# Second attention layer: probabilities transposed behind the query projection, evacuated later, with the sums of squares in the other transposition bank

## The edit

PE: the two transpositions of unit v move from before the query projection to behind it. ACT: the evacuation of the high part moves from before that of the queries to behind the exponential. DVE: the low part moves from before the queries' low part to behind the reciprocal. The four sums of squares go to `t_bank[s % 2]` instead of `t_bank[1 - s % 2]`, and wait for the low part of the unit before (v - 1) in place of v; the transpositions wait for the variance of the slot before.

```diff
 # attn1_pe
                 pe.wait_ge(L.sq_done, k + 1)
-                wait(pe, L.t_lo, g * SLOTS + s)
+                wait(pe, L.t_lo, g * SLOTS + s - 1)
                 wait(pe, L.ssq_var, k - 1)
                 for i in range(4):
-                    mm = pe.matmul(t_bank[1 - s % 2][:, 256 + i:257 + i], sq[:, i * P:(i + 1) * P], ones[:, :],
+                    mm = pe.matmul(t_bank[s % 2][:, 256 + i:257 + i], sq[:, i * P:(i + 1) * P], ones[:, :],
                                    start=True, stop=True)
...
-                if exists(v, UNITS):                      # stood between scores and query projection
-                    pe.wait_ge(L.pn_ready, v + 1)
-                    wait(pe, L.t_lo, v - 1)
-                    wait(pe, L.ssq_var, k - 1, UNITS)
-                    for qt in range(2):
-                        mm = pe.transpose(t_bank[1 - par][:, qt * P:(qt + 1) * P], ...)
-                    mm.then_inc(L.t_mm, 1)
...
+                if exists(v, UNITS):                      # now behind the query projection, before vw
+                    pe.wait_ge(L.pn_ready, v + 1)
+                    wait(pe, L.t_lo, v - 1)
+                    wait(pe, L.ssq_var, k, UNITS)
+                    for qt in range(2):
+                        mm = pe.transpose(t_bank[1 - par][:, qt * P:(qt + 1) * P], ...)
+                    mm.then_inc(L.t_mm, 1)
 # attn1_act: from behind the copy of the scores to behind the exponential
-                if exists(v, UNITS):
-                    act.wait_ge(L.t_mm, v + 1)
-                    wait(act, L.d_mm, u - 4 if sv % 2 == 0 else u - 5)
-                    act.copy(pT1[0][...], t_bank[1 - par][:, 0:256]).then_inc(L.t_hi, 1)
...
                     act.activation(pn1[:, par, :, :], sc1[:, par, :, :], ACT.Exp).then_inc(L.exp_done, 1)
+                if exists(v, UNITS):                      # the same four lines
 # attn1_dve: from behind the scores' last step to behind the reciprocal
-                if exists(v, UNITS):
-                    dve.wait_ge(L.t_hi, v + 1)
-                    dve.tensor_tensor(lo, t_bank[1 - par][:, 0:256], hi.bitcast(F32), ALU.subtract).then_inc(L.t_lo, 1)
...
                     dve.reciprocal(rs[:, par, :], sm[:, par, :]).then_inc(L.rs_ready, 1)
+                if exists(v, UNITS):                      # the same lines
 # query_var
-                    dve.tensor_scalar(rq_var[:, s % 2, :], t_bank[1 - s % 2][:, 256:260], ...)
+                    dve.tensor_scalar(rq_var[:, s % 2, :], t_bank[s % 2][:, 256:260], ...)
```

More of the change, by code:

```diff
@@ L878, in slot @@
                     mm.then_inc(L.s_mm, 1)
-                if exists(v, UNITS):
-                    pe.wait_ge(L.pn_ready, v + 1)
-                    wait(pe, L.t_lo, v - 1)
-                    wait(pe, L.ssq_var, k - 1, UNITS)
-                    for qt in range(2):
-                        mm = pe.transpose(t_bank[1 - par][:, qt * P:(qt + 1) * P],
-                                          pn1[:, 1 - par, 2 * qt:2 * qt + 2, :].rearrange("p h k -> p (h k)"),
-                                          ident[:, :])
-                    mm.then_inc(L.t_mm, 1)
                 if s % 4 == 0:
@@ L925, in slot @@
                         query_sums(g, k - 1, s - 1)
+                if exists(v, UNITS):
[3 more added lines that the diff above has]
+                    for qt in range(2):
+                        mm = pe.transpose(t_bank[1 - par][:, qt * P:(qt + 1) * P],
+                                          pn1[:, 1 - par, 2 * qt:2 * qt + 2, :].rearrange("p h k -> p (h k)"),
+                                          ident[:, :])
+                    mm.then_inc(L.t_mm, 1)
                 if exists(w, UNITS):
@@ L974, in slot @@
                         .then_inc(L.s_low, 1)
-                if exists(v, UNITS):
-                    sv = (s - 1) % SLOTS
-                    act.wait_ge(L.t_mm, v + 1)
-                    wait(act, L.d_mm, u - 4 if sv % 2 == 0 else u - 5)
-                    act.copy(pT1[0][:, sv // 2 % 2, sv % 2, :], t_bank[1 - par][:, 0:256]).then_inc(L.t_hi, 1)
                 if s % 4 == 0:
@@ L1014, in slot @@
                     act.activation(pn1[:, par, :, :], sc1[:, par, :, :], ACT.Exp).then_inc(L.exp_done, 1)
+                if exists(v, UNITS):
+                    sv = (s - 1) % SLOTS
+                    act.wait_ge(L.t_mm, v + 1)
+                    wait(act, L.d_mm, u - 4 if sv % 2 == 0 else u - 5)
+                    act.copy(pT1[0][:, sv // 2 % 2, sv % 2, :], t_bank[1 - par][:, 0:256]).then_inc(L.t_hi, 1)
                 if s >= 4 and exists(g + 1, GROUPS):
@@ L1038, in query_var @@
                     wait(dve, L.rq_ready, k - 1)
-                    dve.tensor_scalar(rq_var[:, s % 2, :], t_bank[1 - s % 2][:, 256:260], 1.0 / HD, L.eps, ALU.mult,
+                    dve.tensor_scalar(rq_var[:, s % 2, :], t_bank[s % 2][:, 256:260], 1.0 / HD, L.eps, ALU.mult,
                                       ALU.add).then_inc(L.ssq_var, 1)
@@ L1067, in slot @@
                         .then_inc(L.nb_ready, 1)
-                if exists(v, UNITS):
-                    sv = (s - 1) % SLOTS
-                    dve.wait_ge(L.t_hi, v + 1)
-                    hi, lo = [x[:, sv // 2 % 2, sv % 2, :] for x in pT1]
-                    dve.tensor_tensor(lo, t_bank[1 - par][:, 0:256], hi.bitcast(F32), ALU.subtract).then_inc(L.t_lo, 1)
                 if s % 4 == 0:
@@ L1107, in slot @@
                     dve.reciprocal(rs[:, par, :], sm[:, par, :]).then_inc(L.rs_ready, 1)
+                if exists(v, UNITS):
+                    sv = (s - 1) % SLOTS
+                    dve.wait_ge(L.t_hi, v + 1)
+                    hi, lo = [x[:, sv // 2 % 2, sv % 2, :] for x in pT1]
+                    dve.tensor_tensor(lo, t_bank[1 - par][:, 0:256], hi.bitcast(F32), ALU.subtract).then_inc(L.t_lo, 1)
                 if exists(w, UNITS):
```

## The computation

```
x = x + tanh(g_xattn[0]) * cross_attention_0(layernorm(x), ctx + latents)
x = x + tanh(g_ffn[0])   * top8_expert_mix(layernorm(x))
x = x + tanh(g_xattn[1]) * cross_attention_1(layernorm(x), ctx)      # the layer changed here
x = x + tanh(g_ffn[1])   * mxfp4_linear(layernorm(x))

# cross_attention_1, x: 4 x 256 x 512, ctx: 4 x 64 x 512, 32 heads of 128
q = rmsnorm(x @ Wq.T) ; k = rmsnorm(ctx @ Wk.T) ; v = ctx @ Wv.T
p = softmax(q k^T / sqrt(128) + mask)       # 64 keys
out = (p v, heads joined) @ Wo.T
```

## Where the time went without the edit

| | |
|---|---|
| time, median of 3 | 1622.43 us (1615.57 to 1625.14) |
| span of the profiled execution | 1612.9 us |
| mean granted clock of PE, whole span | 0.948 |
| PE busy, 1200 to 1300 us | 95.04 of 100 us, granted clock 0.94 |
| DVE busy, 1200 to 1300 us | 93.33 of 100 us |
| ACT busy, 1200 to 1300 us | 43.07 of 100 us |
| POOL busy, 1200 to 1300 us | 50.23 of 100 us |

### Profiler output for the unedited kernel

The page is one execution under the profiler, slowest core; times in us unless marked ns, Lnnn a source line. Parts: engine busy times, 40 slices in busy tenths (PEclk is TensorE's granted clock), DMA queues, the critical chain, the costliest instruction groups (busy, mean ns, idle before and its releaser), DMA issues.

```text
span 1612.9 us, 26954 instructions
## 1 busy us (share of the span) xinstructions
PE 1461.8 (91%) x8198; PEld 1236.7 (77%) x8200; DVE 1118.4 (69%) x2389; ACT 716.0 (44%) x1849; POOL 828.9 (51%) x975
## 2 busy tenths in 40 slices
PE   6899999999999999999998657999999999999836
PEld 5788888888888888888886525777878787787722
DVE  5455555555555555655555595889999999999887
ACT  2454555555545555555454213444444444344410
POOL 5475564753755647537534272545455554544223
PEclk9999999999999999999999978899999999999975
DMA  3010100100101001002000110111020111101001
GB/s 113 8 53 14 34 27 7 46 20 0 52 13 33 26 7 46 20 0 65 13 1 1 46 40 26 34 34 47 26 59 33 33 41 31 53 25 33 1 0 52
DMA packets 27381, 48.69 MB, mean 30 GB/s; under 512 B 3841, under 2 KB 3969, under 8 KB 27330
## 3 DMA queue, kind: packets, MB, share of 16 engines
q1 hardware_dynamic: 27330, 48.06, 9.6%
HBM read 45.95 MB, written 2.10 MB: 30 GB/s over the span
## 4 chain that ended last, share of the span: by engine, by line
PE 62%; DVE 15%; issue 11%; POOL 5%; ACT 5%; DMA 1%; DVEq 0%; POOLq 0%; ACTq 0%; SPq 0%
PE q_bank L274 7%; PE q_bank L275 7%; PE q_bank L276 7%; PE d_bank L274 5%; PE d_bank L276 5%; PE d_bank L275 5%; PE t_bank L448 4%; PE o_bank L485 3%; PE s_bank L274 2%; PE o_bank L276 2%; PE o_bank L274 2%; PE o_bank L275 2%; PE s_bank L276 2%; PE s_bank L275 2%; ACT vw_hi L1026 2%
## 5 line engine op out<-in xcount | busy, mean ns | idle before, releaser
L392 POOL TENSOR_TENSOR probs<-probs,rs 128x256 f32<-128x256 f32 (+1 forms) x192 | 194.5, 1042 | 353.1 <-DVE rs L730 353.1
L591 ACT ACTIVATE probs<-s_bank,nb,rq 128x320 f32<-128x320 f32 x256 | 156.6, 618 | 149.0 <-DVE nb L687 148.9
L274 PE MATMUL q_bank<-xT_lo,wq_hi 128*128 128x512 f32 x480 | 207.7, 433 | 3.4 <-DVE vc_both L755 2.6
L275 PE MATMUL q_bank<-xT_hi,wq_lo 128*128 128x512 f32 x480 | 197.1, 411 | 0.0
L276 PE MATMUL q_bank<-xT_hi,wq_hi 128*128 128x512 f32 x480 | 195.7, 408 | 0.0
L291 POOL TENSOR_TENSOR rq<-rq_var,mhalf 128x4 f32<-128x4 f32 x128 | 130.3, 1018 | 86.7 <-DVE rq_var L1039 80.1
L601 ACT CAST pT_hi<-t_bank 128x512 fp32r<-128x512 f32 x192 | 107.4, 594 | 61.4 <-PE t_bank L448 61.4
L696 DVE TENSOR_TENSOR pT_lo<-t_bank,pT_hi 128x512 fp32r<-128x512 f32 x192 | 125.6, 681 | 12.4 <-ACT pT_hi L601 12.4
L833 POOL TENSOR_TENSOR pn<-pn,rs 128x256 f32<-128x256 f32 x64 | 39.3, 614 | 184.1 <-DVE rs L1107 184.1
L705 DVE TENSOR_TENSOR qT_lo<-q_bank,qT_hi 128x512 fp32r<-128x512 f32 x60 | 41.5, 692 | 114.9 <-ACT sq L622 114.9
L448 PE MATMUL t_bank<-ident,probs 128*128 128x128 f32 x768 | 106.7, 275 | 13.9 <-POOL probs L392 8.6
(11 more groups left out here) (280 smaller groups left out, 4278.7 us busy)
## 6 DMA issues: line engine op xcount, KB each, us to landing
raw_a<-in_wq SPq DMA_DIRECT2D x64, 256.0 KB, 2.6
raw_a<-in_wkv SPq DMA_DIRECT2D x32, 256.0 KB, 2.7
raw_o<-in_wo SPq DMA_DIRECT2D x32, 256.0 KB, 2.7
raw_o<-in_wo SPq DMA_DIRECT2D x8, 512.0 KB, 3.9
raw_a<-in_wo SPq DMA_DIRECT2D x8, 512.0 KB, 3.5
xs<-in_x SPq DMA_DIRECT2D x8, 256.0 KB, 5.0
out<-xs SPq DMA_DIRECT2D x8, 256.0 KB, 2.0
rows_in<-in_fw SPq DMA_DIRECT2D x1, 1024.0 KB, 5.9
```

The lines of the kernel that those rows point to most:

```text
L274: pe.matmul(dst, lhs[0], rhs[1], start=start, stop=False)
L275: pe.matmul(dst, lhs[1], rhs[0], start=False, stop=False)
L392: return pool.tensor_tensor(dst, src, r.unsqueeze(2).to_broadcast([P, 4, n]), ALU.mult)
L591: act.activation(probs[:, par, j, 0:320], s_bank[j % 2][:, 0:320], ACT.Exp, bias=nb[:, par, j:j + 1], scale=rq[:, head, tile:tile + 1], ac ...
```

## Timing with the edit

The edit hardly moved the run time (+0.32%).

| | kernel before | changed kernel |
|---|---|---|
| time, median of 20 runs | 1615.0 us | 1620.92 us |
| lowest to highest | 1609.52 to 1628.44 us | 1617.26 to 1625.06 us |
| ratio, 95% interval | | 1.0032, 1.0017 to 1.0046 |
| span of the profiled execution | 1612.9 us | 1619.7 us |
| mean granted clock of PE, whole span | 0.948 | 0.943 |

The kernel before was timed again beside the changed one; its median of 20 runs, 1615.0 us, is the base from here on.

A forecast was written before the change was run, and what follows sets the result against it. The prediction took DVE to set the second layer's pace. A loss of 21 us on ACT less about 3 us for PE's earlier start made 18 us, forecast 1640 us, with 1618 to 1653 us holding it 8 times in 10.

The forecast's parts named there:

- The loss: Second layer, ACT between exponential and vw_hi: moved evacuation delays vw_lo 0.33 us a slot on average, 21 us over 64.
- The gain: Second layer, PE: its earlier start gives back about 3 us.
- within 0.5%: Outcome case for the whole kernel: time within 0.5% of the kernel before, given a chance of 0.20.
- That DVE sets the pace and its wait for vw_hi is where the change acts: Second layer: DVE busy 93 of 100 us, its one sizeable named wait being for vw_hi, 11.7 us in 24 waits.
- DVE hardly waits for what PE makes: Second layer, 1100 to 1500 us: DVE waits 1.0 us in all for the squares, so PE's freed wait counts little.
- the transpositions' own place: PE, second layer: moving the transpositions puts them 0.2 us later or earlier, counted as little.
- The strongest way to the other side: Where squares release the exponential, freed PE advances ACT's chain over 0.37 us: about 8 us less, 1614 us.

## Looking back

### Why the prediction had the direction and missed the size

The main cause: the change is the sum of a loss on ACT and a gain on PE, and the loss is the larger. With ACT's evacuation of the transposed probabilities put before the exponential and everything else as changed, the kernel took 1607.88 us, so its place behind the exponential costs 1620.92 - 1607.88 = 13 us (8 to 19 us from the ends of both intervals). That kernel took 0.9949 of the kernel before (1616.04 us), so TensorE's new order with the sums in the other bank gives back 8 us, the slower end of the layer already taken off. The difference, about 5 us, is the measured 0.3% (1615.0 to 1620.92 us, ratio 1.0032, 1.0017 to 1.0046).

The prediction added a loss of 21 us and a gain of 3 us to 18 us on top of 1622.43 us. The direction and the mechanism of the loss came out; both terms were mis-sized, and both to the same side, 21 in place of 13 and 3 in place of 8. Another 7 us of the distance from 1640 to 1620.92 us lie in the base, a median of three that 20 runs put at 1615.0 us. The outcome is one of "within 0.5%", to which the prediction gave 0.20.

(A group of four heads passes in eight slots, 0 to 7; vw_hi and vw_lo are the high and low part of the product of values and output weights, written by ACT and then DVE; the squares are those of the queries, made by ACT from what PE has projected.)

- **That DVE sets the pace and its wait for vw_hi is where the change acts: right.** The prediction read this from DVE's busy 93 of 100 us and from 11.7 us of named waits. The wait rose to 18.8 us in the same 400 us, from 24 to 41 times, and with the evacuation out of the chain it fell to 9.4 us in 18.
- **The loss, forecast as 0.33 us a slot and 21 us over 64 slots: the mechanism holds, the size was 13 us by the medians.** In the two traces the layer is 8.0 us shorter with the evacuation before the exponential (1.3 us in the first group, 5.9 us in the six behind it, 0.8 us in the last); what makes up the rest of the 13 us no trace shows. Two things made it smaller than forecast. The evacuation was priced at its duration, 0.377 us; but ACT starts the next operation 0.25 us after this one's start (1253.40 and 1253.65), though it lasts 0.35 us. The rows that the prediction used show the same for the exponential: it lasts 0.42 us, and vw_hi starts 0.32 us after it (1239.05 and 1239.37). The Trainium skill says, in "ScalarE: Activation LUTs", section "What ACT_TABLE_LOAD costs", that back-to-back ACTIVATEs overlap by about 93 ns; this trace agrees with 0.10 us, behind the exponential as behind the evacuation (a CAST in the trace). And some slots had slack: slot by slot the evacuation before the exponential takes 0.10, 0.26, 0.26, 0.24, 0.26, 0.27 and 0.25 us off slots 0 to 6, and adds 0.67 us to slot 7, where the exponential waits for the squares: they end 1.27 us behind DVE's last step there, in the changed kernel 0.36 us, and the evacuation stands behind them.
- **The gain, forecast as 3 us: it was 8 us by the medians (5 to 11 by the interval).** The step that failed here is that DVE hardly waits for what PE makes, taken from DVE's named wait for the squares, 1.0 us. It failed in two ways. First, this wait was read from 1100 to 1500 us, which leaves out the layer's first group. There, from 1011 to 1083 us, the waits of the kernel before (total us, times, longest) show:

```profile
DVE qT_lo L1099 <- ACT sq L1010: 6.3, 3, 3.6
```

  In the changed kernel 1.3 us of this wait are left. This group took 71.0 us before, 67.0 us in the changed kernel, and 65.7 us with the evacuation before the exponential; its slot 3 alone went from 11.4 to 7.9 and 7.7 us.

  Second, DVE's wait for vw_hi hides such waits: vw_hi follows the exponential, and the exponential follows the squares on ACT. In slot 6 of the kernel before, the exponential started 1.09 us after DVE had released it. Its cause is visible one slot earlier, as the timeline of the kernel before shows:

```profile
1196.84 1.02 PE L855 MATMUL t_bank<-ones,sq 128*128 128x1 f32 x8 [2.30 <-issue]
...
1206.67 0.64 ACT L1010 ACTIVATE sq<-q_bank 128x512 f32<-128x512 f32 x1
...
1207.15 0.45 ACT L1014 ACTIVATE pn<-sc 128x256 f32<-128x256 f32 x1
```

  DVE's last step on the scores ends at 1206.06 there. PE stood 2.30 us before the sums, for the low part that DVE wrote at 1196.74 (the profile names no releaser; the sums start 0.10 us behind it); the work behind them came later by that, and part of it ran at the lower clock (granted 0.82 from 1195.0 to 1201.2 us, 0.88 from there to 1206.0), above all the product for vT that only slot 6 has in front of its projection: its matmuls took 415 to 425 ns each on average from 1100 to 1500 us, and take 278 to 292 ns in the changed kernel. So the squares came 1.25 us after DVE's step, and the slot was longer for it. The change takes this wait away: slot 6 went from 10.72 to 9.92 us, and to 9.67 us with the evacuation before the exponential.

  In the traces slot 7 takes this second part back: with the evacuation before the exponential it is 1.35 us longer than before (7.79 to 9.14), slot 6 1.05 us shorter, and groups 1 to 6 together are as long as before (410.2 and 409.6 us). What these two executions keep of the gain is the 5.3 us of group 0, less 4.0 us in the drain, the stretch behind the layer's last unit. They lie 2.9 us apart and the medians 8 us; where the rest of the 8 us lies stays open.
- **What PE's gain was set against was not foreseen.** PE, freed there, runs on to the next thing that DVE owes it. This is the changed kernel's timeline at the beginning of slot 7:

```profile
1204.73 0.33 PE L274 MATMUL o_bank<-wkv_lo,cT_hi 128*128 128x128 f32 x1 [1.69 <-DVE vT_lo L1088]
...
1206.61 0.73 PE L274 MATMUL q_bank<-xT_lo,wq_hi 128*128 128x512 f32 x1
```

  PE waits 1.69 us for vT_lo, and the first matmuls of the projection behind take 0.63 to 0.73 us each in place of 0.40, so that the projection shown lasts 4.1 us in place of 3.0. Slot 7 went from 7.79 to 8.47 us: to 8.05 us in four of six groups, the one shown among them, which is little more than the evacuation's 0.25 us, and to 9.3 us in the two where the projection took 5.1 and 5.2 us. In the drain the last three products of the layer ran at the lower clock, 2.9 in place of 1.6 us each, 4 us in all; in six traces this drain took 15.2 us whenever the transpositions stand behind the projection, and 11.2 us whenever they stand in the old place. Why the clock stays low there was not tried by itself.
- **That the transpositions' own place is worth little: wrong in one sense.** The prediction counted their move as 0.2 us of PE, and the two are 0.4 us of PE wherever they stand; but with the sums in the other bank and the transpositions left in front of the projection the kernel took 1684.43 us, 1.0408 of the kernel before: in the shared bank they then wait 42.0 us in 400 for DVE's variances. The section "PSUM bank collisions raise a hardware error" of the Trainium skill's "PSUM — Partial Sum Buffer" says that two engines may not use one bank at a time in the same partitions, whichever bytes they touch. No run here shows such a collision, since all of them keep these accesses in order; what they show is the price of the order, a wait that moves with the bank. No run moves the transpositions and leaves the sums in the old bank, so what their place alone is worth stays open.
- **The strongest way to the other side** that the prediction named, a freed PE that brings ACT's chain forward where the squares release the exponential, is the one that took most of the loss away by the medians, 8 of 13 us; it was right as a mechanism, and too small to turn the sign.

The two terms don't add in general. A copy of the same shape, put between exponential and vw_hi of the kernel before, cost 30 us (1646.17 us, 1.0186), against 13 us in the changed kernel. There DVE's wait for the squares rose from 1.0 to 13.3 us between 1100 and 1500 us, and in three of six groups two of the projections took 4.1 to 5.4 us in place of 3.0. The reading is that, where the sums wait for DVE, a later DVE stalls PE (20.2 to 23.5 us), and a stalled PE then runs more projections at the lower clock; no run tried this by itself. The Trainium skill's "TensorE: Matmul & The Clock Gate" says in "Part 1: The HAM clock gate" that the throttled clock is the default and that activity releases it; the granted clocks are in line with this, 0.948 over the span of the kernel before and 0.934 with the copy.

### What to carry to other kernels

When work moves on an engine that has time to spare, ask into which chain it moves: here 0.25 us a slot, on an engine that is idle more than half of the time, cost 13 us of 1621 by standing between two steps that the pace-setting engine waits for, in place of in front of them. Price such an operation by the distance from its start to the next one's. A wait named after one engine can hide another: before counting an engine off, follow the releaser back (DVE waits for vw_hi, that for the exponential, that for the squares, those for PE), and read waits over the whole stretch that a change touches, its first group too. And a freed PE gains only up to the next thing that the pace-setter owes it, with the clock lost again at the new stall.

### What the hardware showed unexpectedly

- Stalls of PE of 1.7 and 2.3 us were followed by matmuls at the lower of the two clock levels: behind the 1.7 us in slot 7 of the changed kernel the query projection took 4.1 to 5.2 us in place of 3.0 us.
- The last three products of the layer took 1.6 us each in the three kernels with the transpositions in the old place and 2.9 us each in the three with them behind the projection, 4 us of the whole time; in the changed kernel the granted clock was 0.50 throughout that stretch, in the kernel before 0.89.
- On ACT an evacuation of 128 x 256 lasts 0.35 us, and the next operation starts 0.25 us after its start.
